# A six-part transformer kernel: other orders in the context product and the routing, norms and loads moved ahead in the last two stages, and an fp32 output product

### Which function is being tuned?

```python
x = x + _L0_attn_ref(_layernorm(x), Wq, Wk, Wv, Wo, rms_w)         # chunked decay attention
x = x + _L0_xattn_ref(_layernorm(x), ctx_2048)                     # fp8-rounded rows times fp8-rounded context
x = x + _L0_ffn_ref(_layernorm(x), gate_w, wg, wu, wd, sg, su, sd) # top 6 of 32 experts, and a shared one
x = x + _L1_attn_ref(_layernorm(x), weight_qkv, weight_proj)       # causal attention, grouped keys
x = x + _L1_xattn_ref(_layernorm(x), ctx_2048, ctx_2048)           # causal attention to the context
x = x + _L1_ffn_ref(_layernorm(x), conv_w, Wq, Wk, Wv, Wg, router_w, Wout)

# _layernorm: (x - mean) / sqrt(var + 1e-5)
# core of _L1_ffn_ref, the last part (sequence of 4 positions, 512 in the batch, 16 heads):
x = silu(x_prev * conv_w[:, 0] + x * conv_w[:, 1])
q, k, v, g = silu(x @ Wq), x @ Wk, x @ Wv, x @ Wg
scores = softmax(einsum('bhld,hdr->bhlr', v, router_w))            # the larger of two ways is kept
qk = tril(einsum('bhld,bhmd->bhlm', q_exp, k_exp) * HDK ** -0.5)
o = einsum('bhlm,bhmd->bhld', qk, v); o = (o - mean(o)) / sqrt(var(o) + 1e-5)
out = (silu(g) * o) @ Wout
```

### What does the change do?

The context product (phase_b): ACT scales a pair of tiles ahead of casting the transposed context, dequantizes the first pair one iteration sooner, and DVE splits the first transposed context later in its iteration. At its end the mean, rstd and shift for the next stage are computed there, part by part.

```diff
@@ -809,6 +813,12 @@
                     pool.wait_ge(added, p + 1)
                     nc.gpsimd.tensor_tensor(pair_rows(p), pair_rows(p), magic[:, p % 2], ALU.subtract).then_inc(rounded, 1)
                 core.clear_used()
+                for n, part in enumerate(next_parts):
+                    cols = slice(part.start, part.stop)
+                    pool.wait_ge(next_moments, part.stop)
+                    nc.gpsimd.tensor_scalar(core.rstd[:, cols], core.moments[:, cols, 1], LN_EPS, None, ALU.add).then_inc(next_shifted, 1)
+                    pool.wait_ge(next_shifted, n + 1)
+                    nc.gpsimd.tensor_tensor(core.rstd[:, cols], core.rstd[:, cols], core.neg_half[:, cols], ALU.pow).then_inc(next_rstd, 1)
 
             @block.scalar
             def _(act):
...
@@ -852,11 +862,13 @@
                     nc.scalar.copy(xt_hi[:, i % 4], by_chunk(x_bank(i)[:])).then_inc(xt_hi_done, 1)
 
                 for j in range(-5, PAIRS):
+                    if 0 <= j + 3 < PAIRS:
+                        scale(j + 3)
                     if j == -3:
                         for n in range(KB):
                             split_w(n)
-                    if 0 <= j + 3 < PAIRS:
-                        scale(j + 3)
+                    if j == -2:
+                        dequantize(0)
                     if j + 5 < PAIRS:
                         normalize(j + 5)
                     if j == -1:
@@ -867,7 +879,7 @@
                             split_w(i + KB)
                         if 0 <= i < NT - 2:
                             split_x(i + 2)
-                    if 0 <= j + 2 < PAIRS:
+                    if 0 < j + 2 < PAIRS:
                         dequantize(j + 2)
 
             @block.tensor
...
@@ -960,14 +972,24 @@
                     nc.vector.tensor_tensor(core.x[:, i], core.x[:, i], o_bank(i)[:], ALU.add).then_inc(x_done, 1)
                     dve.wait_ge(x_done, i + 1)
                     nc.vector.bn_stats(core.stats[:, i, :], core.x[:, i]).then_inc(stats_done, 1)
+                    if i + 1 in (8, 14, NT):
+                        finish(next_parts[(8, 14, NT).index(i + 1)])
+
+                def finish(part):
+
+                    for t in part:
+                        dve.wait_ge(stats_done, t + 1)
+                        nc.vector.bn_aggr(core.moments[:, t, :], core.stats[:, t, :]).then_inc(next_moments, 1)
+
+                def finish_shift():
+                    dve.wait_ge(next_rstd, 3)
+                    nc.vector.scalar_tensor_tensor(out=shift[:], in0=core.moments[:, :, 0], scalar=-1.0, in1=core.rstd[:],
+                                                   op0=ALU.mult, op1=ALU.mult).then_inc(next_shift, 1)
 
                 for n in range(3):
                     moments(n)
                 make_shift(0)
                 for j in range(-5, PAIRS):
-                    if j == -3:
-                        for n in range(KB):
-                            split_w(n)
                     if j == -1:
                         split_x(0)
                         split_x(1)
...
@@ -982,12 +1004,16 @@
                             split_w(i + KB)
                         if 0 <= i < NT - 2:
                             split_x(i + 2)
+                    if j == -3:
+                        for n in range(KB):
+                            split_w(n)
                     if j == -5:
                         make_shift(1)
                     if j == -4:
                         make_shift(2)
                 add(NT - 1)
-                dve.wait_ge(stats_done, NT)
+                finish_shift()
+                dve.wait_ge(next_shift, 1)
     core.end_phase()
 
```

```diff
-                pool_stats(pool)
+
+                def split(e):
+                    pool.wait_ge(up_hi_done, e + 1)
+                    nc.gpsimd.tensor_tensor(up_lo[:, e], up_raw[:], up_hi[:, e].bitcast(F32), ALU.subtract).then_inc(up_done, 1)
+                    pool.wait_ge(down_hi_done, e + 1)
+                    nc.gpsimd.tensor_tensor(down_lo[:, e], down_raw[:], down_hi[:, e].bitcast(F32), ALU.subtract).then_inc(down_done, 1)
+
+                for e in range(SHARED):
+                    split(e)
                 for t in range(NT):
                     pool.wait_ge(slot_done, t // GT + 1)
                     for k in range(TOPK):
...
             def _(act):
-                act.wait_ge(loaded_gate, NLOAD)
-                act.wait_ge(gate_zero, 2)
-                nc.scalar.copy(gate_hi[:, :, 0:NX], gate[:]).then_inc(gate_hi_done, 1)
-                nc.scalar.copy(ones_b[:], ones).then_inc(masks_done, 1)
-                nc.scalar.copy(upper_b[:], upper).then_inc(masks_done, 1)
+                def normalize(t):
+                    nc.scalar.activation(xn[:, t], core.x[:, t], ACT.Identity, scale=core.rstd[:, t:t + 1], bias=core.shift[:, t:t + 1])\
+                        .then_inc(xn_done, 1)
+
+                def tables():
+                    act.wait_ge(loaded_gate, NLOAD)
+                    act.wait_ge(gate_zero, 2)
+                    nc.scalar.copy(gate_hi[:, :, 0:NX], gate[:]).then_inc(gate_hi_done, 1)
...
+                        normalize(t + 3)
                     xt(t)
+                    if t == 1:
+                        tables()
                     if t % GT == 1 and t > GT:
                         lanes_of(t // GT - 1)
                     if t % GT == 2 and t > GT:
...
@@ -1207,8 +1262,6 @@
 
             @block.tensor
             def _(pe):
-                pe.wait_ge(gate_done, 1)
-
                 def x_transpose(t):
...
@@ -1219,6 +1272,8 @@
 
                 def lanes_of(g):
                     pe.wait_ge(xt_done, GT * (g + 1))
+                    if g == 0:
+                        pe.wait_ge(gate_done, 1)
                     if g >= 2:
                         pe.wait_ge(lane_done, g - 1)
...
@@ -1310,27 +1365,12 @@
 
             @block.vector
             def _(dve):
-                dve_stats(dve)
-                dve.wait_ge(gate_hi_done, 1)
-                nc.vector.tensor_tensor(gate_lo[:, :, 0:NX], gate[:], gate_hi[:, :, 0:NX].bitcast(F32), ALU.subtract).then_inc(gate_done, 1)
-                dve.wait_ge(rstd_ready, 1)
-                dve.wait_ge(loaded_gate, NLOAD)
                 steps = Count(dve, dve_step)
-
...
-                def normalize(t):
-                    nc.vector.tensor_scalar(xn[:, t], core.x[:, t, :], core.moments[:, t, 0:1], core.rstd[:, t:t + 1],
-                                            ALU.subtract, ALU.mult).then_inc(xn_done, 1)
 
                 def xt(t):
                     dve.wait_ge(xt_hi_done, t + 1)
                     nc.vector.tensor_tensor(xt_lo[:, t], bank[t % 2][:].rearrange("p (c n) -> p c n", c=EC),
                                             xt_hi[:, t].bitcast(F32), ALU.subtract).then_inc(xt_done, 1)
-
-                def split(e):
-                    dve.wait_ge(up_hi_done, e + 1)
-                    nc.vector.tensor_tensor(up_lo[:, e], up_raw[:], up_hi[:, e].bitcast(F32), ALU.subtract).then_inc(up_done, 1)
-                    dve.wait_ge(down_hi_done, e + 1)
-                    nc.vector.tensor_tensor(down_lo[:, e], down_raw[:], down_hi[:, e].bitcast(F32), ALU.subtract).then_inc(down_done, 1)
 
                 def choose(g):
                     rows = slice(GT * g, GT * (g + 1))
...
 
-                normalize(0)
-                normalize(1)
                 for t in range(NT):
-                    if t + 2 < NT:
-                        normalize(t + 2)
                     xt(t)
+                    if t == 2:
+                        dve.wait_ge(gate_hi_done, 1)
+                        nc.vector.tensor_tensor(gate_lo[:, :, 0:NX], gate[:], gate_hi[:, :, 0:NX].bitcast(F32), ALU.subtract).then_inc(gate_done, 1)
+                        dve.wait_ge(loaded_gate, NLOAD)
                     if t % GT == 3 and t > GT:
                         choose(t // GT - 1)
```

```diff
@@ -1815,6 +1854,9 @@
             def _(sp):
                 sp.dma_start(wq[:], chunked(w_qkv)).then_inc(loaded[0], 16)
                 sp.dma_start(wo[:], chunked(w_out)).then_inc(loaded[1], 16)
+                sp.wait_ge(loaded[1], 16)
+                sp.dma_start(ahead.context, ctx_in[0].rearrange("(c p) e -> p c e", p=P)).then_inc(context_loaded, 16)
+                sp.wait_ge(context_loaded, 16)
 
             @block.gpsimd
             def _(pool):
```

```diff
-        context = sb("e_context", [P, NB, TPB, E])
+        later = sb("e_context", [P, NB - 1, TPB, E])
+        context = [ahead.context] + [later[:, b] for b in range(NB - 1)]
         mask = sb("e_mask", [P, P])
...
-                for b in range(NB):
-                    sp.dma_start(context[:, b], ctx_in[b].rearrange("(c p) e -> p c e", p=P)).then_inc(loaded_ctx[b], 16)
+                for b in range(1, NB):
+                    sp.dma_start(context[b], ctx_in[b].rearrange("(c p) e -> p c e", p=P)).then_inc(loaded_ctx[b], 16)
```

(116 more changed lines are left out.)

34 lines of the change are left out of this document (14 added, 20 removed).

### Where does the old version spend its time?

How to read it: one execution, slowest core, us unless ns; L and a number is a source line. 1 busy time by engine, 2 the same in 40 slices (tenths; PEclk the granted TensorE clock), 3 DMA queues, 4 the chain that set the end, 5 groups by cost and what they waited for, 6 DMA issues and landing times. The chain is left out here.

```text
span 2005.8 us, 34014 instructions
## 1 busy us (share of the span) xinstructions
PE 1727.1 (86%) x10987; PEld 1382.7 (69%) x10988; DVE 1266.2 (63%) x2355; ACT 762.6 (38%) x1944; POOL 1046.7 (52%) x994
## 2 busy tenths in 40 slices
PE   5989995776997999999999578876999998688994
PEld 4777773665997999999999444434666665476773
DVE  6555655867224566556665469973677766488775
ACT  2243345732112323332333234433555565434431
POOL 3455574522777999888910376712334321655540
PEclk8999997888998999999999789986999999799997
DMA  7970102012557777777744454402000000200000
GB/s 268 396 279 17 38 22 80 21 51 76 209 209 228 241 237 243 239 222 229 237 137 137 157 160 125 132 19 85 1 2 1 2 2 4 104 6 17 22 16 26
DMA packets 107713, 235.63 MB, mean 117 GB/s; under 512 B 12848, under 2 KB 19568, under 8 KB 107440
## 3 DMA queue, kind: packets, MB, share of 16 engines
q1 hardware_dynamic: 75120, 135.12, 19.6%
q0 software_dynamic: 27360, 89.68, 14.2%
q10 hardware_dynamic: 5088, 8.84, 1.2%
HBM read 133.46 MB, written 100.14 MB: 116 GB/s over the span
## 5 line engine op out<-in xcount | busy, mean ns | idle before, releaser
L1640 PE MATMUL bank<-r_up_hi,r_xt_hi 128*128 x508 | 182.5, 359 | 0.0
L1642 PE MATMUL bank<-r_up_lo,r_xt_hi 128*128 x508 | 171.6, 338 | 0.0
L1641 PE MATMUL bank<-r_up_hi,r_xt_lo 128*128 x508 | 170.9, 336 | 0.0
L2290 ACT ACTIVATE e_prob<-bank,e_neg_top 128x128 f32<-128x128 f32 (+3 forms) x256 | 131.7, 525 | 101.3 <-DVE e_neg_top L2442 95.8
L2442 DVE TENSOR_REDUCE e_neg_top<-bank 128x2 f32<-128x256 f32 (+3 forms) x128 | 104.1, 823 | 66.5 <-PE bank L2353 64.2
L1709 DVE TENSOR_TENSOR r_ht_lo<-bank,r_ht 128x128 fp32r<-128x128 f32 x127 | 37.0, 291 | 165.1 <-ACT r_ht L1597 165.1
L1137 POOL DMA_INDIRECT x_slots<-c_xn,c_slot_i x96 | 93.9, 978 | 80.8 <-DVE c_slot_i L1384 51.9
L1825 POOL DMA_INDIRECT d_picked<-y_slots,c_slot_i x96 | 107.3, 1117 | 27.9 <-issue 27.9
L2363 PE MATMUL bank<-ident,e_prob 128*128 128x128 f32 x640 | 107.8, 290 | 11.1 <-DVEq L2464 4.2
L1597 ACT CAST r_ht<-bank 128x256 fp32r<-128x256 f32 x127 | 47.3, 373 | 181.9 <-PE bank L1650 181.9
L1591 ACT ACTIVATE r_act_g<-bank 128x192 f32<-128x192 f32 x127 | 42.1, 332 | 166.4 <-PE bank L1642 166.4
(11 more groups left out here) (403 smaller groups left out, 5293.9 us busy)
## 6 DMA issues: line engine op xcount, KB each, us to landing
r_rows<-x_slots SPq DMA_DIRECT2D x127, 256.0 KB, 3.3
y_slots<-r_y SPq DMA_DIRECT2D x127, 256.0 KB, 2.8
x_slots<-c_zeros SPq DMA_DIRECT2D x15, 2048.0 KB, 19.0
c_up_raw<-in_wg_all_dram POOLq DMA_DIRECT2D x15, 384.0 KB, 4.1
c_up_raw<-in_wu_all_dram POOLq DMA_DIRECT2D x15, 384.0 KB, 4.7
r_up_raw<-in_wg_all_dram POOLq DMA_DIRECT2D x15, 384.0 KB, 4.5
r_up_raw<-in_wu_all_dram POOLq DMA_DIRECT2D x15, 384.0 KB, 4.8
rounded_context<-a_w_raw ACTq DMA_DIRECT2D x16, 256.0 KB, 2.0
```

The lines of the kernel that those rows point to most:

```text
L1640: nc.tensor.matmul(out, xt_hi[:, u.slot(2), c], hi, start=c == 0, stop=False)
L1641: nc.tensor.matmul(out, xt_lo[:, u.slot(2), c], hi, start=False, stop=False)
L1642: last = nc.tensor.matmul(out, xt_hi[:, u.slot(2), c], up_lo[:, k, c, :].rearrange("p a n -> p (a n)"), start=False, stop=c == EC - 1)
L2290: nc.scalar.activation(prob[:, u % 2, j, 0:cols], bank[j][:, 0:cols], ACT.Exp, bias=neg_top[:, PLACE[t] % 4, h:h + 1], accum_out=total[:, ...
```

### What were the times without the change?

| what | us |
|---|---|
| median of 3 runs (2004.35 to 2009.08) | 2005.15 |
| the profiled execution, its time | 2007.54 |
| its span in the profile | 2005.8 |
| PE, DVE, POOL, ACT busy | 1727.1, 1266.2, 1046.7, 762.6 |
| phase_b: span, DVE's first to PE's last work | 328 to 429 |
| phase_c: start of its statistics | 430 |
| phase_e: first DMA issue | 1374 |
| phase_f: first DMA issue | 1703 |

### What was expected?

The prediction took the path to be one engine handing over to another, stage after stage. Its terms 11 + 4 + 2 + 6 + 16 = 39 us gave 1966 us, range 1946 to 1986.

### Did it help?

The kernel needs nearly the same time, 0.24% less.

The changed kernel took 2001.2 us (median of 20 runs, 1989.9 to 2012.05), the kernel before, timed beside it, 2006.24 us (20 runs, 2002.48 to 2009.08). The ratio is 0.9976, 95% interval 0.9966 to 0.9986: faster by 0.24%, or 5 us, where 39 us were forecast. The changed kernel also scatters more: 22 us between its extremes against 7.

The account below looks back on a forecast made before the run.

Parts of the forecast that it names:

- small statistics on VectorE give 1 us back: Context attention: small statistics added on VectorE cost 1 us of the about 3 us gained there.
- the change adds nothing on the scale of what it takes away: Whole kernel: added work is small beside what is removed, except matmul passes in the last stage.
- The routing: Normalisations go to ScalarE, splits to GpSimd, first transposes skip the gate: 11 us less, after 2 us back for statistics.
- 4 in the context product: Context product: scaling and dequantizing the first pair sooner saves perhaps 4 us of PE's 12.0 us idle.
- VectorE was nearly the whole path: Routing, once the gate was cast: VectorE's normalisations (about 0.5 us a tile) and splits (1.75 us per up split) dominated.
- The early loads: Last stage: the some 8 us wait for Wk disappears, statistics move to the stage before: 5 us net.
- about 3 us: Context attention's head: of PE's 10.5 us wait for the context about 3 us goes; mask and casts still come first.
- The fp32 output product: Last stage: a ScalarE copy releases the output product, ending its 15.3 us wait for at_lo; fp32 passes cost more.
- 10 in the steady part: Last stage: about 1 us per tile gained over twelve tiles, VectorE becoming almost as long as PE: 10 us.
- 6 in the tail: Last stage's tail: the output product runs beside the dots instead of after them: 6 us.
- 1 for the weights: Last stage: output weights that need no rounding save 1 us.
- 3.5 us per tile: Last stage: the fp32 output product takes 3.5 us per tile at full clock, against 2.8 us before.

### Why was the prediction wrong?

The forecast was 1966 us from five terms, 39 us in all. The direction held, and the size did not: 5 us were measured.

- **The step that failed** was "small statistics on VectorE give 1 us back" in the context attention, in a forecast that opens with the claim that the change adds nothing on the scale of what it takes away, except matmul passes in the last stage. It priced the new instructions by their duration and didn't ask where GpSimd's in-order program would stand when it reached them. GpSimd was put to take each batch's root two iterations before VectorE makes the batch's last moments. It stood for 13.0 us each at the first two roots, and the next tiles' norms and additions queued behind. At the first, VectorE waited 2.5 us for such an addition, and TensorE ran dry for 2.8 us. After that the granted clock fell to 0.50, the 1.2 GHz level, for over 20 us. Two cycles of the stage grew from 39.4 and 39.0 us to 51.0 and 48.4 us.
- **This is the main cause of the small gain.** With the root five iterations later, and nothing else altered, the two cycles took 39.9 and 38.7 us, and the kernel took 1977.1 us instead of 2001.2 us (ratio to the kernel before 0.9845 instead of 0.9976). With the statistics alone put into the kernel before, it took 2031.2 us against 2007.9 of the kernel before. Without the blocked queue the change is worth 1.55%, or 31 us, which lies in the forecast's range.
- **The routing was mis-sized:** 11 us were forecast there and 4 in the context product. The routed experts started 4.1 us sooner in the changed kernel and 7.6 us sooner with the later root, 0.8 and 0.5 us of which had arisen ahead of the context product. The premise "VectorE was nearly the whole path" isn't borne out. Its 40.8 us busy of 50 were a high share of a loop of hand-overs: transposes on TensorE, hi cast on ScalarE, lo split on VectorE, and back for the next but one tile. With norms and splits taken off, VectorE had 26.4 us of work in 47.7 us, and waited 17.4 us in 14 stretches for ScalarE's casts (4.1 us in 6 before). From the first norm to the first scatter the routing took 51.9 us before and 54.1 us in the changed kernel. With the later root it took 50.6 us, and with norms and splits put back on VectorE 51.7 us. The kernel's time in that run (1982.0 against 1977.1 us) can't exclude a larger effect. What was gained came from statistics and gate off the head, less the time that statistics now take at the end of the context product (428.93 to 430.2 us before, 425.5 to 428.3 us after, from the last statistics to the next stage).
- **The early loads** were nearly of the forecast size. The last stage's first product started 13.0 us after its first issue instead of 19.2, and its statistics cost 1.9 us more at the end of the stage ahead: 4.3 us net of 5 forecast. In the context attention the first scores came 2.3 us sooner after the stage's start ("about 3 us" forecast), held by the mask, not the context. The stage as a whole didn't get shorter: in two profiled executions with the later root it took 334.4 and 332.8 us against 329.6 us before, 1.9 us of it the statistics at its end.
- **The fp32 output product** came out near the forecast in its sum, and not in its parts. Put alone into the kernel before, it gained 16 us by the medians, where 10 in the steady part, 6 in the tail and 1 for the weights were forecast. In that run's profile the last stage is 12.3 us shorter: 4.4 us ahead of the first output product, 3.5 from there to the twelfth, 4.4 in the tail. The step "3.5 us per tile" held, with 3.43 us. But of the 15.3 us of waits a part only moved ahead, to the transposes of the attention rows, which waited 16.2 us for VectorE there and 12.4 us in the changed kernel, against 4.6 us before. So the near agreement of 16 and 17 is in part luck.
- **The sum without the blocked queue** is 16 + 4.3 us in the last stage and 3.3 to 7.1 in the two early ones, less 1.3 to 2.9 in the context attention: 21 to 26 us. The measured 31 us are 5 to 10 more. The profiled execution with the later root was the slowest of its five, and its span is 21.1 us shorter than that of the kernel before, so that execution itself leaves little over; where the faster ones gained the rest isn't shown.

The clock's share of the loss can be read: in the 14 us from 1527 to 1541 TensorE was busy for all 14.00 us at the 1.2 GHz level, where the corresponding cycle of the kernel before ran at 0.96 of full speed on average. The Trainium skill's page "TensorE: Matmul & The Clock Gate", section "Part 1: The HAM clock gate", says that the gate lowers the clock to 1.2 GHz when TensorE was idle and raises it again when it was busy. The trace agrees with the fall, after a stretch of 3 us with TensorE busy for 1.01 us. On the rise this case shows both. In the same cycle of the kernel before, the clock fell at 1519 us and was back at 1.00 at 1523 us, with TensorE busy for 4.00 of 4 us; in the changed kernel it took over 20 us of a busy TensorE. If being busy had brought the clock back as soon there, each bubble would have cost little more than its own 2 to 3 us (an estimate from the waits), and not the 11.7 and 9.5 us measured; here the measurement decides. What held the clock down so long stays open.

### What carries over to other kernels?

- Before an operation is moved ahead into an engine's in-order program, write down in which iteration its inputs are made and in which it is asked for. If it is asked for first, the whole queue behind it waits, and a place a few iterations later can be free: here five iterations were worth 24 us.
- A high busy share in a stage doesn't make an engine its limit. If the loop passes through three engines, taking work from one moves the wait to the next; look for what ends each engine's idle time, in the stage itself, before pricing the move by its duration.
- A short bubble on TensorE can be followed by a loss of several times its length, when the clock falls after it (2.8 us and 11.7 us here). So look at the granted clock in the windows after a stall, and not at the stall alone.

### What did the runs show of the hardware?

- The granted clock stayed at 0.50 while TensorE was busy for 14.00 of 14 us, more than 10 us after the stall had ended, and was at 0.92 on average in the window 1541 to 1551 us. In the kernel before, a fall in the same cycle was over within 4 us, with TensorE as busy.
- The clock can also fall with no such stall: in the profiled execution with the later root a cycle without a root took 34.06 us at 0.80, where the kernel before and the changed one took 28.8 and 29.2 us at 1.00. In the stage's first cycle it was the kernel before that lost, with 35.1 us at 0.69 against 28.6 us at 0.88. The cause was not found.
- An fp32 matmul of 512 columns costs 0.86 us at full clock (3.43 us for four, and 6.72 us for four in the tail at a clock of 0.55), 1.2 times three fp32r matmuls (0.70 us). GpSimd took 3.53 us for a split of 1536 elements per partition that took VectorE 1.75 us, and 4.15 us for two norms with two per-partition scalars, where ScalarE takes 0.82 us for one.
